# Cross-attention and a routed linear-attention layer on eight cores: v of position 0 moved ahead of the second tile's attention products, that tile's convolution moved to ScalarE and GpSimd, gates of position 0 moved behind v of position 1

**Profile.** One profiled execution on the slowest core, in us unless ns is written; L12 is line 12 of the kernel. 1 busy time (PEld: TensorE's weight loads), 2 busy tenths in 40 slices (PEclk: granted clock), 3 DMA queues, 4 the chain that ended last, 5 costly groups with the idle time before them and its releaser, 6 DMA issues.

```text
span 88.1 us, 1303 instructions; the slowest of 8 cores (87.4 to 88.1 us)
## 1 busy us (share of the span) xinstructions
PE 55.3 (63%) x439; PEld 35.9 (41%) x439; DVE 67.0 (76%) x139; ACT 45.7 (52%) x110; POOL 26.2 (30%) x40
## 2 busy tenths in 40 slices
PE   0000000392000793399999695999999999999980
PEld 0000000120000792399849461565666666442640
DVE  1073953998999999589957899963999999987330
ACT  6023569696990039069999856026626213493100
POOL 0000054859329076900001100020230796390000
PEclk9999999999999999655899999999999999999999
DMA  2999999799999999799950000022000000000221
GB/s 37 322 145 318 301 283 322 229 248 355 422 346 293 247 361 235 209 377 376 309 175 4 0 0 0 7 57 62 0 0 0 7 0 0 0 0 0 109 70 60
DMA packets 3639, 13.84 MB, mean 157 GB/s; under 512 B 817, under 2 KB 1457, under 8 KB 2481
## 3 DMA queue, kind: packets, MB, share of 16 engines
q1 hardware_dynamic: 3634, 13.77, 50.8%
HBM read 12.98 MB, written 0.52 MB: 153 GB/s over the span
## 4 chain that ended last, share of the span: by engine, by line
PE 45%; DVE 24%; DMA 20%; SPq 4%; ACT 2%; issue 1%; POOL 1%; ACTq 0%
PE bank L819 22%; DMA craw<-in_ctx 20%; DVE cmax L384 10%; PE bank L869 4%; PE bank L785 4%; PE bank L883 4%; DVE xmax L378 4%; PE bank L801 3%; PE bank L751 3%; SPq L169 2%; PE bank L858 2%; DVE ctx_c L464 1%; DVE ctx_a L459 1%; PE bank L810 1%; ACT y L270 1%
## 5 line engine op out<-in xcount | busy, mean ns | idle before, releaser
L235 ACT ACTIVATE squares<-X,nmean 128x512 f32<-128x512 f32 x16 | 11.1, 714 | 7.1 <-DVE nmean L396 6.9
L739 PE MATMUL bank<-mask_row,ones 1*64 1x512 f32 x8 | 3.7, 1066 | 16.7 <-DMA mask_row<-in_mask 16.7
L378 DVE TENSOR_REDUCE xmax<-squares 128x2 f32<-128x1024 f32 x8 | 9.5, 1208 | 0.3 <-ACT squares L235 0.3
L384 DVE TENSOR_REDUCE cmax<-craw 128x1 f32<-128x1024 f32 x8 | 9.4, 1213 | 0.4 <-DMA craw<-in_ctx 0.4
L257 ACT ACTIVATE ctx_z<-craw,sc 128x2048 fp8e4<-128x2048 f32 x4 | 7.9, 2001 | 3.1 <-DVEq L456 3.1
L671 POOL TENSOR_TENSOR tree<-X 128x512 f32<-128x512 f32 x4 | 5.1, 1268 | 14.0 <-DMA X<-in_x 14.0
L391 DVE BATCH_NORM_STATS2 bst<-X 128x6 f32<-128x512 f32 x6 | 3.9, 685 | 5.6 <-DMA X<-in_x 5.6
L739 PEld LDWEIGHTS bank<-mask_row,ones 1*64 1x64 f32 x8 | 0.8, 213 | 17.9 <-issue 17.9
L819 PE MATMUL bank<-Wv,y 128*64 128x264 f32 x64 | 7.7, 388 | 0.0
L819 PE MATMUL bank<-Wqk,y 128*64 128x256 f32 x64 | 7.6, 380 | 0.1
L819 PE MATMUL bank<-Wg,y 128*64 128x256 f32 x64 | 7.3, 381 | 0.0
(11 more groups left out here) (125 smaller groups left out, 118.5 us busy)
## 6 DMA issues: line engine op xcount, KB each, us to landing
X<-in_x SPq DMA_DIRECT2D x3, 1024.0 KB, 13.0
craw<-in_ctx SPq DMA_DIRECT2D x4, 512.0 KB, 20.5
craw<-in_ctx SPq DMA_DIRECT2D x2, 1024.0 KB, 20.6
X<-in_x SPq DMA_DIRECT2D x2, 512.0 KB, 5.1
Wvt<-in_w_v_turned SPq DMA_DIRECT2D x1, 1024.0 KB, 22.0
Wqk<-in_w_qk SPq DMA_DIRECT2D x1, 1024.0 KB, 23.5
Wg<-in_w_g SPq DMA_DIRECT2D x1, 1024.0 KB, 22.6
Wo<-in_w_o SPq DMA_DIRECT2D x1, 1024.0 KB, 23.0
```

The costliest lines, as they stand in the source:

```text
L235: ins = nc.scalar.activation(squares[:, n % 3, i % PARTS, :], X[:, i, :], ACT.Square, bias=nmean[:, i:i + 1], accum_out=None if c in MOMEN ...
L378: nc.vector.tensor_reduce(xmax[:, c * PARTS:(c + 1) * PARTS], squares[:, n % 3, :, :], AX, ALU.max).then_inc(s_xmax, 1)
L384: return nc.vector.tensor_reduce(cmax[:, h:h + 1], craw[:, h // 2, h % 2 * width:(h % 2 + 1) * width], AX, ALU.max, apply_absolute_value=True)
L739: ins = nc.tensor.matmul(ps_mask[l // 2][rows(l % 2), :], ones[:, 0:TOK], mask_row[:, l, :], start=True, stop=True)
```

**Old kernel.**

| | us |
|---|---|
| three runs, median (lowest to highest) | 89.16 (88.92 to 89.61) |
| the profiled execution's own time | 89.88 |
| its span on the slowest core, core 2 | 88.1 |
| busy in that span: TensorE, VectorE, ScalarE, GpSimd | 55.3, 67.0, 45.7, 26.2 |
| TensorE's share of the chain that ended last | 45% |

**Task.**

```python
# x, ctx: (4, 512, 512)
x = x + fp8(layernorm(x)) @ fp8(ctx)              # one scale for all of x, one for all of ctx
h = layernorm(x).transpose(1, 0, 2)               # 512 rows, 4 positions, 512 channels
h = silu(h_prev * conv_w[:, 0] + h * conv_w[:, 1])   # h_prev: the position before
q, k, v, g = silu(h @ Wq), h @ Wk, h @ Wv, h @ Wg
q, k = rotary(q), rotary(k)                       # 16 heads
logits = einsum('bhld,hdr->bhlr', v, router_w)    # two routes per head
# top route as one-hot; q times its softmax score / running count of that route, k times one-hot
o = (tril(q_exp @ k_exp.T) * 16 ** -0.5) @ v
out = (silu(g) * layernorm_per_head(o)) @ Wout
x = x + out
```

**Modification.**

- v of position 0 goes ahead of all three parts of tile 1; its bank changes from 3 to 2, and it waits for pieces of the centred Wv, which ScalarE copies in another order.
- VectorE makes the first half of a context part ahead of tile 0's normalisation.
- Tile 1's convolution: ScalarE makes both scaled copies, GpSimd adds them. VectorE's `convolve(1)` goes.
- The weight is multiplied into `same` by GpSimd (`claim`), no longer into `coef` by VectorE; VectorE's order of shares, turns and dots changes.
- g of 0 comes behind v of 1, ahead of qk of 2. The output rows of positions 0 and 1 are no longer split around the turn of position 2.
- The warm-up ahead of the context maximum has 74 products, not 48.

```diff
-        ps_v = bank[3], bank[7], bank[3], bank[7]
+        ps_v = bank[2], bank[7], bank[3], bank[7]
...
+            def tap_last(k):
+
+                nc.scalar.activation(behind[:, k, :], xnT(k, 1, 3), ACT.Copy, scale=taps[:, k, 0:1]).then_inc(s_tap2, 1)
...
             take_own(1)
+            take_wv(4)
             nc.scalar.activation(silu_warm[:, :], mhalf[:, 0:1], ACT.Silu)
             silu_first()
             tap_here(0)
+            take_wv(5)
+            take_wv(6)
+            take_wv(7)
             silu_y(1)
-            for u in range(4, 8):
-                take_wv(u)
...
             tap_here(1)
+            for k in range(K):
+                tap_last(k)
...
             take_v(1)
+            take_g(0)
             take_qk(2)
...
-            take_g(0)
...
             add_x1(0)
+            ctx_a_round(2, 0)
             normalise(0)
-            ctx_a_round(2)
+            ctx_a_round(2, 1)
             ctx_c_round(2)
-            convolve(0)
+            convolve_first()
...
             normalise(1)
-            convolve(1)
             turn(1)
             dot(0, 2)
+            share_of(0)
+            turn(2)
             pick(0)
             pick(1)
-            share_of(0)
             weigh(0)
             weigh(1)
-            turn(2)
             dot(2, 1)
             head_squares(0, 2)
+            share_of(1)
             dot(3, 1)
             pick(2)
             pick(3)
-            share_of(1)
             weigh(2)
...
+            def claims(t):
+
+                pool.wait_ge(s_weight, t + 1)
+                n = 2 * t + 2
+                two = slice(2 * t, 2 * t + 2)
+                nc.gpsimd.tensor_tensor(claim[:, two, 0:n, :], same[:, two, 0:n, :],
+                                        weight[:, two, :].unsqueeze(2).broadcast_to([P, 2, n, HEADS]), ALU.mult).then_inc(s_claim, 1)
+
...
+            for pair in range(2):
+                two = slice(2 * pair, 2 * pair + 2)
+                pool.wait_ge(s_tap, K + 2 * pair + 2)
+                pool.wait_ge(s_tap2, 2 * pair + 2)
+                nc.gpsimd.tensor_tensor(conv[:, 1, two, :], conv[:, 1, two, :], behind[:, two, :], ALU.add).then_inc(s_conv, 1)
+            choices(0)
+            claims(0)
             choices(1)
+            claims(1)
...
-            keep_warm(48)
+            keep_warm(74)
...
             project_qk(0)
-            attend((2, 3), "z")
-            attend((2, 3), "a")
-            attend((2, 3), "c")
             project_v(0)
+            attend((2, 3), "zac")
             project_qk(1)
             turn_x1(1)
             project_v(1)
+            project_g(0)
             project_qk(2)
             project_v(2)
             project_v(3)
             project_qk(3)
-            project_g(0)
             project_g(1)
             project_g(2)
             project_g(3, (0, 1, 2))
             turn_z(0)
             turn_z(1)
             project_g(3, (3,))
-            project_rows((0, 1, 2))
+            project_rows()
             turn_z(2)
-            project_rows((3,))
             turn_z(3)
```

More of the change, by code:

```diff
@@ L86, in xattn_ffn_kernel @@
         conv = sb("conv", [P, OWN, K, P])
+        behind = sb("behind", [P, K, P])
         y = sb("y", [P, OWN, K, P])
@@ L89, in xattn_ffn_kernel @@
         pairs = sb("pairs", [P, 2, 2, HEADS])
-        agree, same, coef = (sb(n, [P, L, L, HEADS]) for n in ("agree", "same", "coef"))
+        agree, same, claim, coef = (sb(n, [P, L, L, HEADS]) for n in ("agree", "same", "claim", "coef"))
         dots = sb("dots", [P, 10 * HEADS])
@@ L156, in xattn_ffn_kernel @@
         s_y = [sem(f"s_y{l}") for l in range(L)]
-        s_route, s_cnt, s_same, s_pick, s_weight, s_x1h = (sem(f"s_{n}") for n in ("route", "cnt", "same", "pick", "weight", "x1h"))
+        s_tap2 = sem("s_tap2")
+        s_route, s_cnt, s_same, s_pick, s_weight, s_claim, s_x1h = (
+            sem(f"s_{n}") for n in ("route", "cnt", "same", "pick", "weight", "claim", "x1h"))
         s_QK, s_V, s_G = sem("s_QK"), sem("s_V"), sem("s_G")
@@ L456, in _, with ctx_a_round @@
             dve.sem_inc(s_sc, 1)
-            def ctx_a_round(l):
-                nc.vector.tensor_scalar(ctx_a[:, l, :], craw[:, l, :], sc[:, 0:1], 0.5, ALU.mult, ALU.mult,
-                                        saturate=False).then_inc(s_ctx_a, 1)
+            def ctx_a_round(l, half_=None):
+                at = slice(0, K * D) if half_ is None else slice(half_ * K * D // 2, (half_ + 1) * K * D // 2)
+                ins = nc.vector.tensor_scalar(ctx_a[:, l, at], craw[:, l, at], sc[:, 0:1], 0.5, ALU.mult, ALU.mult,
+                                              saturate=False)
+                if half_ != 0:
+                    ins.then_inc(s_ctx_a, 1)
             def ctx_c_round(l):
@@ L490, in normalise, with convolve_first @@
                                         ALU.subtract, ALU.mult).then_inc(s_xn, 1)
-            def convolve(t):
+            def convolve_first():
                 dve.wait_ge(s_taps, 16)
@@ L496, in convolve @@
                     if k % 2 == 0:
[L497 to L502, removed]
+                        dve.wait_ge(s_tap, k + 2)
+                    here = conv[:, 0, k, TOK:P]
+                    ins = nc.vector.scalar_tensor_tensor(out=here, in0=xnT(k, 0, 1), scalar=taps[:, k, 0:1], in1=here,
                                                          op0=ALU.mult, op1=ALU.add)
-                    if k == K - 1 or t and k % 2:
-                        ins.then_inc(s_conv, 1)
+                ins.then_inc(s_conv, 1)
             def turn(l):
@@ L543, in pick @@
                 n = l + 1
-                dve.wait_ge(s_same, l // 2 + 1)
+                dve.wait_ge(s_claim, l // 2 + 1)
                 nc.vector.scalar_tensor_tensor(out=coef[:, l, 0:n, :],
                                                in0=dots[:, DOT_AT[l] * HEADS:(DOT_AT[l] + n) * HEADS].rearrange("p (m h) -> p m h", m=n),
-                                               scalar=0.5 * HDK ** -0.5, in1=same[:, l, 0:n, :], op0=ALU.mult,
+                                               scalar=0.5 * HDK ** -0.5, in1=claim[:, l, 0:n, :], op0=ALU.mult,
                                                op1=ALU.mult).then_inc(s_pick, 1)
@@ L551, in weigh @@
                 n = l + 1
-                dve.wait_ge(s_weight, l // 2 + 1)
                 dve.wait_ge(s_pick, l + 1)
-                link(nc.vector.tensor_tensor(coef[:, l, 0:n, :], coef[:, l, 0:n, :],
-                                             weight[:, l, :].unsqueeze(1).broadcast_to([P, n, HEADS]), ALU.mult))
                 values = spent[:, 2048:2048 + n * 2 * BLOCK].rearrange("p (g c) -> p g c", c=BLOCK)[:, :, 0:P]
@@ L720, in _ @@
                 nc.gpsimd.tensor_tensor(ln2[:, t, 1:2], ln2[:, t, 0:1], mhalf[:, 0:1], ALU.pow).then_inc(s_rstd2, 1)
-                if t:
-                    choices(0)
+            for pair in range(2):
[5 more added lines that the diff above has]
+            claims(0)
             choices(1)
+            claims(1)
             def head_powers(first, n):
@@ L812, in turn_x1, with project @@
                         ins.then_inc(s_xnT, 1)
-            def project(ps, w, l, width, blocks=range(K)):
+            def project(ps, w, l, width, blocks=range(K), pieces=None):
                 for k in blocks:
+                    if pieces:
+                        pe.wait_ge(s_wve, pieces[k])
                     pe.wait_ge(s_y[l], (k + 1, 1, k // 2 + 1, 1)[l])
@@ L826, in project_qk @@
                     pe.wait_ge(s_wve, 8)
+                if l == 2:
+                    pe.wait_ge(s_ve, 1)
                 if l == 3:
@@ L831, in project_v @@
             def project_v(l):
[L832 to L835, removed]
+                if l == 2:
+                    pe.wait_ge(s_wve, 6)
+                if l == 3:
+                    pe.wait_ge(s_ve, 2)
+                project(ps_v[l], Wv[:, :, :, :].rearrange("p k h n -> p k (h n)"), l, 2 * BLOCK,
+                        pieces=(5, 5, 6, 8) if l == 0 else None).then_inc(s_V, 1)
             def project_g(l, blocks=range(K)):
@@ L859, in turn_z, with project_rows @@
                 ins.then_inc(s_zT, 1)
-            def project_rows(blocks):
+            def project_rows():
                 pe.wait_ge(s_wo, 16)
@@ L865, in project_rows @@
                 pe.wait_ge(s_qe, 4)
-                for b in blocks:
+                for b in range(K):
                     h, j = b // 2, b % 2
@@ L870, in project_rows @@
                                                Wo[:, b, :], start=b == 0, stop=b == K - 1)
-                if blocks[-1] == K - 1:
-                    ins.then_inc(s_E, 1)
+                ins.then_inc(s_E, 1)
             def project_halves(l):
```

**Outcome.** New time over old: 1.0427, so slower.

The changed kernel takes 93.00 us (92.84 to 93.39 in four runs) beside 89.31 for the kernel before (88.92 to 89.61): a ratio of 1.0427, interval 1.0360 to 1.0494. In the two profiled executions the slowest core's span goes from 88.1 to 90.9 us.

A forecast was written before the change was run, and what follows sets the result against it. It took the chain to the first two positions' normalised outputs, which TensorE waits for, as the bound: 89.16 + 2.5 (later outputs) - 0.6 (clock won back) = 91.0 us, range 89.7 to 92.2.

The forecast's parts named there:

- the delay to the first normalised outputs: VectorE's outputs of positions 0 and 1, which TensorE turns next: to end at 78.35 instead of 75.86, 2.5 us later.
- The gates: Position 0's 16 gate products on TensorE, ahead of qk of 2 and v of 2 and 3: 1.9 us.
- v of position 0 ahead of tile 1's attention parts: On TensorE: attention parts end at 57.35 instead of 56.44, xn comes at 60.55 instead of 59.64, the turn 0.7 us later.
- the counts: GpSimd's counts, which VectorE's weights await: to end at 72.9 instead of 70.29, with v of 3 copied 2.6 us later.
- the convolution taken off VectorE: VectorE's 1.1 us of convolution, moved to other engines: said only to lengthen an earlier wait.
- everything after that (about 12.2 us) hangs on this moment, and its work is the same: After VectorE finishes the first two positions' normalised outputs at 75.86: about 12.2 us of work, the same in the changed kernel.
- the clock won back at the start: 26 extra warm-up products fill 2.8 us idle ahead of the context maximum, after which the clock fell: 0.6 us back.

**Why the prediction had the direction and not the size.**

It forecast 91.0 us, 1.7 more than the 89.31 measured beside the change; the time rose by 3.7, to 93.00, beyond its upper end of 92.2. Below, stretches are counted from the start of x1 of tile 0 (its rows after attention), because cores reach it at different times. Tile 0 holds positions 0 and 1, tile 1 positions 2 and 3.

**Main cause.** The first normalised outputs, those of positions 0 and 1, come 2.45 us later on every core at full clock: 32.16 after x1 and not 29.71. TensorE, which needs them next, has by then waited 1.93 us, and on half of the cores it is granted the half clock (1.2 GHz, the lower of its two levels) behind that wait: 11.4 us to the end and not 9.93. The slowest core is one of these. One move alone brings 1.49 of these 2.45: the gates of position 0, put ahead of qk of position 2, hold up everything VectorE needs for these outputs. With only this move made in the kernel before, qk of 2 starts 1.73 us later, the outputs end 1.49 later (31.20 after x1), and the time goes from 90.40 to 91.44. The rest of the change does not simply add to that: in the changed kernel with the gates put back, qk of 2 waited 0.46 us for y of position 2, whose convolution is now on ScalarE and GpSimd, and the outputs came only 0.97 earlier (compared at 0.81 of the clock).

**Right in the sum, partly by luck: the delay to the first normalised outputs.** The prediction summed it to 2.5; it is 2.45. The path is the one it named: VectorE waits for GpSimd's counts of the routes of positions 2 and 3. They end at 72.03, VectorE's share, their reciprocal, follows at 72.06, and the last dots start at 72.44. But two of its terms were too large. The gates were put at 1.9 and cost 1.73. v of position 0 ahead of tile 1's attention parts was put at 0.9 later for that tile's xn and 0.7 for its turn, and costs 0.68 and 0.49; with v moved alone in the kernel before, xn is also 0.68 late on cores at full clock. So qk of 2 starts 2.21 later and not 2.6. That the counts still come 2.62 later, where 2.6 was forecast, is luck: a term that the sum put at nothing made up the difference. It said that the convolution taken off VectorE only lengthens an earlier wait. On ScalarE and GpSimd that work stands ahead of the routes of tile 0, whose counts come 1.65 later, with VectorE idle for 3.90 us before them. VectorE, which now also turns q and k of position 2 first, gives positions 0 and 1 to ScalarE's squares 2.73 later, and ScalarE copies v of position 3 only behind these, 2.73 later as well. With the gates moved alone the counts came 1.55 later for their 1.73, without such an extra. How it divides between the convolution's place and VectorE's order was not run alone.

**Wrong: "everything after that (about 12.2 us) hangs on this moment, and its work is the same".** The work is the same, but the clock is not. The sum itself had the outputs 2.5 later and TensorE's products only 0.7, as the gates were moved and not added, so it had opened a wait of nearly 2 us and gave it no price. On the slowest core (core 3) the clock was 0.51 and 0.64 in the 4 us behind that wait, and the end took 11.37 us, 1.31 more than before; on core 7, with the same wait, it took 9.93. That the half clock comes behind the wait is shown; that the wait alone brings it is not. With the gates moved alone a wait of 1.45 brought it on no core of the profiled execution. With the wait filled, none of six cores at full clock had it, where 15 of 32 have it unfilled.

**Mis-sized: the clock won back at the start, put at 0.6.** It was read from one execution, in which one core happened to have lost the most (mean clock 0.961). The 26 extra warm-up products alone, in the kernel before, took 89.87 to 89.54: 0.33.

With the terms as measured, though in different executions: 2.45 + 1.31 - 0.33 = 3.4, of the 3.7.

**What did not count.** GpSimd's power (the last step of the layer norm's scale) took 0.99 us beside VectorE's half context part, for 0.55. With the part whole again it took 0.55, but tile 1's xn came no earlier and the time was the same 95.24, both at the 0.81 clock told of next. The unsplit output rows cost nothing: 9.93 to the end at full clock, against 10.06.

**A second loss, outside the measured 93.0.** Run again later, the same changed kernel took 95.24 beside 89.87. Most cores were granted 0.81 of the clock from about 55 us on, and in every execution six or more had a mean clock under 0.95. The kernel before with v of position 0 moved alone took 95.22, with the same 0.81; with the gates alone or the warm-up alone, on the same chip, no execution had it. At this clock TensorE's products are the limit: 45.5 us from x1 to the end with v moved alone and with the whole change, and 95.80 us with the gates put back. So there v's place is the whole loss and the gates add nothing. Filling TensorE's wait between the attention parts with products of the identity, in the old order, did not bring the 0.81, but on another chip; what in v's place does it is open. The four executions that gave 93.0 have no core at 0.81; why they were spared is open, and which chip they ran on is not known.

**What to carry to other kernels.**

Moving products ahead of their need delays the products behind them by nearly their full length (here 1.73 us for 1.90), as far as those would not have waited anyway; follow that to the engine that ends the chain before taking the filled wait for a gain. Work taken off a busy engine can come back as a later start of something else: follow it on the engines that take it over. When a sum makes another engine the later one, price the wait it opens on TensorE, with the clock behind it, and not only the delay. A clock loss read from the slowest core of one execution can be more than the median gains (0.6 read, 0.33 measured), and a denser stretch on all cores should be timed on more than one occasion (93.00 and 95.24 here).

**What the runs showed of the hardware that was not expected.**

- A third value of the granted clock. With v of position 0 ahead of the attention parts it falls from 1.00 to 0.81 at about 55 us, after TensorE has gone from qk of 0 through v to the attention parts without a wait, and stays there to the end, through a wait of 1.1 us too. The 16 products of v or qk then take 2.3 to 2.4 us for 1.9 to 2.0. The Trainium skill, "TensorE: Matmul & The Clock Gate", section "Seeing it yourself", describes a peak-current limiter that takes a whole die to 13/16 of the clock; the 0.81 agrees with 13/16. The die does not: in the changed kernel run again cores 0 and 1 kept the full clock at 55 to 77 us while cores 2 and 3 of the same die had 0.81, and with v moved alone and with the context part whole cores 4 and 5 fell at 54 to 56 us, 6 and 7 at 64 to 66. Here it went by pairs of cores.
- GpSimd's power of a 128x1 operand took 0.99 us while VectorE made a half context part (f32 to fp8, 0.74 us) and 0.55 while VectorE stood still. The Trainium skill, "GPSIMD Engine Reference", section "1. Specifications", says that GpSimd shares its SBUF interfaces with VectorE and contends with VectorE's instructions in a two-port mode or with two SBUF inputs. This row agrees in direction; that the half part runs in such a mode no run here shows.
- The same wait of 1.93 to 1.95 us brought the half clock on four cores and not on the other four, in one execution.
